# Graph attention and experts on one core: scan operands in PSUM, rank search respread over the rounds

### What does this kernel compute?

```python
def _L0_gnn_ref(x, edge, W, a_l, a_r):
    h = (x @ W).reshape(N, H, F)                        # 6250 x 4 x 64
    e = leaky_relu(h_l[row] + h_r[col], 0.2)            # one score per edge and head
    m = segment_max(e, row, N)
    ex = exp(e - m[row])
    att = ex / segment_sum(ex, row, N)[row]
    return segment_sum(att[:, :, None] * h[col], row, N)

x = x + _L0_gnn_ref(_layernorm(x), edge_index, ...)
x = x + _L0_ffn_ref(_layernorm(x), ...)  # attention by dst, top 2 of 4 experts, gelu
```

### What was edited?

Three places write the marks or the scores to PSUM before a scan reads them; the rounds of the search take 20, 20 and 8 steps in place of 16 each, the last round is written out, and part of the ranks' closing work is moved into it.

```diff
 # Spread.vector (second layer's starts): newrun copied to PSUM, 512 columns at a time
-        for h in range(HEADS):
-            q.step(v.tensor_tensor_scan(self.seed[:, :, h], self.runs.newrun[:, :], self.seed[:, :, h], -BIG, ALU.add, ALU.max))
-        q.wait()
+        for a in range(0, self.J, size):
+            q.step(v.tensor_copy(bank, self.runs.newrun[:, a:a + size]))
+            q.wait()
+            for h in range(HEADS):
+                seed = self.seed[:, a:a + size, h]
+                q.step(v.tensor_tensor_scan(seed, bank, seed, self.seed[:, a - 1:a, h] if a else -BIG, ALU.add, ALU.max))
+            q.wait()
 # Attend (second layer): the score lies in PSUM, the raw sum in drop
+        self.score = self.factor[:, 0, :, :]
-        q.step(v.tensor_tensor(self.score[:, :, :], self.own_edge[:, :, u * U:(u + 1) * U],
+        raw = self.drop[:, 0, :, :]
+        q.step(v.tensor_tensor(raw, self.own_edge[:, :, u * U:(u + 1) * U],
+        q.step(v.scalar_tensor_tensor(out=self.score, in0=raw, scalar=SLOPE, in1=raw, op0=ALU.mult, op1=ALU.max))
 # ChainRuns.fill_runs
+        newrun = self.att.psS[0][0:CHAINS, :, :].rearrange("p a b -> p (a b)")[:, 0:self.index.M]
+        q.step(v.tensor_copy(newrun, self.newrun))
-            q.step(v.tensor_tensor_scan(self.seeds[:, :, h], self.newrun, self.seeds[:, :, h], -BIG, ALU.add, ALU.max))
+            q.step(v.tensor_tensor_scan(self.seeds[:, :, h], newrun, self.seeds[:, :, h], -BIG, ALU.add, ALU.max))
 # ChainAttend (first layer): the score lies where TensorE put the gathered part
+        self.score = self.psE[0:WIDE, :, 0:LIVE]
-        v.tensor_tensor(self.score[:, :, :], self.own[z][:, :, :].rearrange("p l h -> p h l"), self.psE[0:WIDE, :, 0:LIVE], ALU.add)\
-            .then_inc(self.s_taken, 1)
+        raw = self.drop[:, :, 0:LIVE]
+        q.step(v.tensor_tensor(raw, self.own[z][:, :, :].rearrange("p l h -> p h l"), self.score, ALU.add))
-        v.wait_ge(self.s_taken, n(GROUPS, z + 2))
+        q.wait()
+        q.step(v.scalar_tensor_tensor(out=self.score, in0=raw, scalar=SLOPE, in1=raw, op0=ALU.mult, op1=ALU.max))
         ...
         q.step(v.tensor_copy(self.held[:, z, :], self.high[:, :, LIVE - 1]))
+        v.sem_inc(self.s_taken, 1)
         v.sem_inc(self.s_drop, 1)
 # the rounds
-            ahead, per_round = 1, 16
-            shares = [range(0, 8), range(8, per_round), range(0), range(0), range(0), range(0)]
+            ahead, per_round, at_last = 1, 20, 8
+            shares = [range(0, 8), range(8, 14), range(0), range(14, per_round), range(0), range(0)]
+            found_last = ahead + per_round * (rest - 1)
 # TensorE
-                    with pe.Fori(0, rest) as r:
+                    with pe.Fori(0, rest - 1) as r:
                     ...
-                    found2.ranks.end_rows(pe)
+                    for z in range(GROUPS):
+                        weights(n_last, z)
+                        if z == 0:
+                            for i in range(at_last):
+                                found2.ranks.rows(pe, found_last, found_last, i)
+                            found2.ranks.end_rows(pe)
+                        products(n_last, z)
+                        if z == 0:
+                            found2.ranks.nexts(pe, 0, 0, T)
 # VectorE
-                    with v.Fori(0, rest) as r:
+                    with v.Fori(0, rest - 1) as r:
                     ...
-                    found2.positions(v)
+                    for z in range(GROUPS):
+                        att.one_hots(v, n_last, z, ChainAttend.EARLY)
+                        att.scores(v, n_last, z)
+                        if z == 0:
+                            for i in range(at_last):
+                                found2.ranks.below(v, found_last, found_last, i)
+                        if z == 1:
+                            found2.positions(v)
+                        att.weigh_rows(v, n_last, z)
+                        if z == 0:
+                            found2.begin_positions(v)
```

More of the change, by code:

```diff
@@ L434, in end_rows @@
         self.count_past(pe)
-        self.nexts(pe, 0, 0, self.t.T)
     def bases(self, v):
@@ L542, in read, with begin_positions @@
         do(v.tensor_copy(x.patch_idx[:, :], next_row))
+    def begin_positions(self, v):
+        self.ranks.bases(v)
+        self.ranks.firsts(v, 0, self.ranks.t.T)
     def positions(self, v):
         x, t, q = self.index, self.ranks.t, self.q
-        self.ranks.bases(v)
-        self.ranks.firsts(v, 0, t.T)
         self.ranks.positions(v, 0, 0, t.T, x.start_idx)
@@ L600, in sync, with vector @@
         sp.dma_start(self.seed[:, :, :], self.starts.rearrange("(p j) h -> p j h", p=P)).then_inc(self.s_seed, 16)
-    def vector(self, v):
-        q = self.q
+    def vector(self, v, bank):
+        q, size = self.q, bank.shape[1]
         q.eng = v
@@ L633, in __init__ @@
         self.ring = [sb(f"ring{i}", [P, U, W]) for i in range(self.RING)]
-        self.score, self.high = sb("score", [P, HEADS, U]), [sb(f"high{i}", [P, HEADS, U + 1]) for i in range(2)]
+        self.high = [sb(f"high{i}", [P, HEADS, U + 1]) for i in range(2)]
         self.drop = sb("drop", [P, 2, HEADS, U])
         self.factor = ctx.enter_context(nc.psum_tensor(f"{tag}_factor", [P, 2, HEADS, U], F32))
+        self.score = self.factor[:, 0, :, :]
         self.s_rows = [sem(f"rows{i}") for i in range(self.RING)]
@@ L684, in scores @@
         q.wait()
-        q.step(v.scalar_tensor_tensor(out=self.score[:, :, :], in0=self.score[:, :, :], scalar=SLOPE,
-                                      in1=self.score[:, :, :], op0=ALU.mult, op1=ALU.max))
+        q.step(v.scalar_tensor_tensor(out=self.score, in0=raw, scalar=SLOPE, in1=raw, op0=ALU.mult, op1=ALU.max))
         q.wait()
@@ L1909 @@
 CHAINS = GROUPS * WIDE
-UNIT_STEPS = 30
+UNIT_STEPS = 31
 class ChainIndex:
@@ L2181, in __init__ @@
         self.own = [sb(f"own{z}", [WIDE, LIVE, HEADS]) for z in range(GROUPS)]
-        self.score, self.high = sb("score", [WIDE, HEADS, LIVE]), sb("high", [WIDE, HEADS, LIVE])
+        self.high = sb("high", [WIDE, HEADS, LIVE])
         self.ends = sb("ends", [WIDE, LIVE])
@@ L2396, in scores @@
         q.wait()
-        q.step(v.tensor_tensor(self.drop[:, :, 0:LIVE], self.score[:, :, :], self.both[:, HEADS:2 * HEADS, 0:LIVE],
+        q.step(v.tensor_tensor(self.drop[:, :, 0:LIVE], self.score, self.both[:, HEADS:2 * HEADS, 0:LIVE],
                                ALU.subtract))
@@ L2715, in gnn_moe_kernel @@
             rest = chains.steps - SHORT_ROUNDS - TURNING
-            ahead, per_round = 1, 16
-            shares = [range(0, 8), range(8, per_round), range(0), range(0), range(0), range(0)]
-            assert 2 * TURNING == LONG and ahead + per_round * rest == T
+            ahead, per_round, at_last = 1, 20, 8
+            shares = [range(0, 8), range(8, 14), range(0), range(14, per_round), range(0), range(0)]
+            found_last = ahead + per_round * (rest - 1)
+            assert 2 * TURNING == LONG and found_last + at_last == T
+            n_last = counter(0, chains.steps - 1)
             n0 = counter(0, 0)
@@ L2853, in _ @@
                                 found2.ranks.below(v, r * per_round + ahead, r * per_round + ahead, i)
-                        q.leave(rest)
-                    found2.positions(v)
+                        q.leave(rest - 1)
+                    for z in range(GROUPS):
[9 more added lines that the diff above has]
+                            found2.begin_positions(v)
         early.close()
@@ L2962, in _ @@
                             if i == FIRST_UNIT - 1:
-                                spread.vector(v)
+                                spread.vector(v, att.factor[:, :, :, :].rearrange("p a h u -> p (a h u)"))
                             if i in scored:
```

### Where does the old version spend its time?

How to read it: one execution, slowest core, us unless ns; L and a number is a source line. 1 busy time by engine, 2 the same in 40 slices (tenths; PEclk the granted TensorE clock), 3 DMA queues, 4 the chain that set the end, 5 groups by cost and what they waited for, 6 DMA issues and landing times. The chain is left out here.

```text
span 2600.8 us, 26571 instructions
## 1 busy us (share of the span) xinstructions
PE 1829.4 (70%) x7736; PEld 1419.5 (55%) x7740; DVE 1951.5 (75%) x3922; ACT 679.2 (26%) x1487; POOL 1685.7 (65%) x1747
## 2 busy tenths in 40 slices
PE   4621623555545454667567999999999899999638
PEld 3420202434434342334345778888888788888537
DVE  8888977999777888767676757766777666666747
ACT  7710001323222222133232521111211111121136
POOL 0000777777777777777754777777777777777460
PEclk9955866767777676888787889999999999999869
DMA  5121226657656666576667731222222222222567
GB/s 173 58 16 47 65 67 198 225 190 243 221 197 220 197 220 203 177 246 214 207 213 270 185 82 35 61 49 49 49 49 61 39 59 49 49 49 43 179 213 284
DMA packets 153243, 354.36 MB, mean 136 GB/s; under 512 B 55065, under 2 KB 95695, under 8 KB 143459
## 3 DMA queue, kind: packets, MB, share of 16 engines
q1 hardware_dynamic: 68161, 189.12, 20.4%
q0 software_dynamic: 68672, 120.59, 20.0%
q10 hardware_dynamic: 16324, 43.71, 4.4%
HBM read 180.24 MB, written 172.06 MB: 135 GB/s over the span
## 5 line engine op out<-in xcount | busy, mean ns | idle before, releaser
L649 POOL DMA_INDIRECT at_ring<-table,e_col x732 | 697.5, 953 | 223.1 <-issue 223.1
L2223 POOL DMA_INDIRECT at_ring<-table,at_idx x693 | 679.2, 980 | 211.1 <-issue 210.8
L2315 PE MATMUL at_psS<-at_ring,at_hot 128*128 128x260 f32 x1584 | 436.5, 439 | 94.5 <-DVEq L2421 87.2
L2315 PEld LDWEIGHTS at_psS<-at_ring,at_hot 128*128 128x128 f32 x1584 | 318.9, 218 | 203.7 <-issue 82.0
L1638 PE MATMUL ffn_psH<-xnT,ffn_space 128*128 (+1 forms) x896 | 362.6, 548 | 0.3 <-ACT ffn_space L1705 0.3
L919 DVE SCALAR_TENSOR_TENSOR pick_prod<-const_iota,pick_tile,pick_rows 128x400 f32<-128x400 f16 x292 | 171.0, 627 | 252.3 <-PE pick_rows L899 243.0
L2337 ACT ACTIVATE at_ring<-at_psS 128x520 f32<-128x520 f32 (+1 forms) x432 | 237.7, 567 | 465.2 <-PE at_psS L2315 465.0
L1651 PE MATMUL ffn_psY<-ffn_space 128*128 128x256 f32 x1568 | 358.8, 381 | 0.0
L1651 PEld LDWEIGHTS ffn_psY<-ffn_space 128*128 128x128 f32 x1568 | 299.5, 191 | 53.2 <-issue 13.4
L1705 ACT ACTIVATE ffn_space<-ffn_psH,ffn_b 128x448 f32<-128x448 f32 x224 | 129.7, 630 | 667.7 <-PE ffn_psH L1638 667.6
L1638 PEld LDWEIGHTS ffn_psH<-xnT,ffn_space 128*128 128x128 f32 x896 | 268.3, 311 | 47.7 <-issue 2.3
(11 more groups left out here) (438 smaller groups left out, 2557.4 us busy)
## 6 DMA issues: line engine op xcount, KB each, us to landing
at_sums<-at_ring SPq DMA_DIRECT2D x72, 1452.0 KB, 6.0
products<-ffn_space ACTq DMA_DIRECT2D x28, 512.0 KB
at_ring<-table,e_col POOLq DMA_INDIRECT x831
at_sums<-at_ring SPq DMA_DIRECT2D x16, 768.0 KB
late_space<-products SPq DMA_DIRECT2D x24, 512.0 KB, 6.3
at_ring<-table,at_idx POOLq DMA_INDIRECT x693
products<-ffn_space ACTq DMA_DIRECT2D x28, 384.0 KB
late_space<-products SPq DMA_DIRECT2D x24, 384.0 KB, 6.6
```

The lines of the kernel that those rows point to most:

```text
L649: g.indirect_dma_start(self.ring[z][:, k, 0:TW], None, self.table, bass.IndirectOffsetOnAxis(ap=self.runs.col[:, u * U + k:u * U + k + 1], ...
L2223: g.indirect_dma_start(self.ring[z][:, k, 0:self.TW], None, self.table, bass.IndirectOffsetOnAxis(ap=self.idx[:, z, k:k + 1], axis=0)).the ...
L2315: last = pe.matmul(self.psS[at % 2][:, k - lo, 0:TW], self.hot[:, b, k, :], rows[:, b * self.SUB + k, 0:TW], start=True, stop=True)
```

### How fast was the old version?

| what | value |
|---|---|
| median of 3 runs | 2603.76 us (2602.64 to 2607.0) |
| profiled execution, its own time | 2602.79 us |
| its span | 2600.8 us |
| VectorE busy | 1951.5 us (75%), 3922 instructions |
| TensorE busy | 1829.4 us (70%) |
| GpSimd busy | 1685.7 us (65%), almost all gathers |
| gathers of rounds 2 to 8, L2223 | 693 of 980 ns, and 0.3 us between two |
| rank search, L415 | 196 counts, mean 691 ns |
| store of a block of sums, 1452 KB | 6.0 us from issue to landing |

### What was predicted before the run?

The prediction took GpSimd's unbroken gathers as the bound: 3 us of possible gain against 1 to 2 us of copies and extra waits, so 1 us faster, 2602.5 us, with 2597 to 2608 in 8 of 10 cases.

### What happened to the run time?

Run time went down by 0.52%.

The changed kernel takes 2593.62 us (median of 5 runs, 2590.9 to 2596.61) where the kernel before takes 2603.78 us: a ratio of 0.9948, 95% interval 0.9937 to 0.9959, so 10 us or half a per cent faster. The prediction said 2602.5 us, and 2597 at the lowest.

A forecast was written before the change was run, and what follows sets the result against it.

The forecast's parts named there:

- no faster VectorE moves its last gather: Where the change acts, GpSimd's gathers never stop, the last issued at 1342.98 us; 2 to 3 us can be won.
- The scans' own speed: Scans: no row shows a PSUM operand halving their 2.2 ns per element; if it did, about 4 us won.
- The search is moved and not removed: Search rounds: a round of 20 delays later rounds by what the last round then saves, VectorE and TensorE being nearly serial.
- The closing work at the end: Stage's end: closing work ended at 1388.3 us, but last stores take 6 us to land; moving it gives almost nothing.
- The way to the other side: Two rounds of 20 searches delay a unit's stores until GpSimd waits for its slot: about 10 us, 2613 us; slower 0.12.

### Why was the prediction wrong?

**The main cause.** The kernel became 10 us faster (ratio 0.9948) because the gathers that GpSimd issues one after the other became shorter, and they set the pace of the second attention and, up to the search rounds, of the first. A gather is held up when VectorE meanwhile scans two operands in SBUF. Before, four seed scans of 2.26 us (the scans over the marks of a whole layer, one per head) made four gathers take 2.46, 1.86, 1.86 and 1.86 us; with the marks in PSUM the gathers took 0.94 to 0.95 us, and the scans 2.26 us as before. With the seed scans' marks back in SBUF, and all else as in the change, about 5 of the 10 us were lost (2598.95 us, ratio 0.9967), with 16-bit marks as with 32-bit ones (0.9969). The rest comes with the units' scores in PSUM: with the seed scans alone changed the kernel took 2598.85 us, with the units' scores moved too 2592.61 on the same chip, and the 693 gathers of rounds 2 to 8 took 673.8 us after the change where they took 679.2. With the scans' operands alone moved to PSUM, and the rank search as it had been, the kernel took 2592.61 us against 2607.06 for the kernel before on the same chip (0.9945); with only the search moved it took 2602.84 us (0.998).

**The step that failed: "no faster VectorE moves its last gather".** The prediction took the gather stream as a fixed clock, because GpSimd waits for no semaphore in it, and from that worked out a bound: the last unit's rows at 1348.7 us of the span, at most 2 to 3 us to be won, or 4 if PSUM halved the scans. GpSimd indeed waited for no semaphore, but the gathers themselves were stretched. The last gather of the stage moved from 1342.98 to 1334.24 us, and the last unit began at 1343.69, 5 us under the bound. The trace of before held the sign: most gathers took 0.95 us, but the mean was 1,021 ns in the first round, with gathers of 1.86 to 2.46 us beside the seed scans, and 980 ns in the other rounds. A stream that never waits but whose instructions vary in length may be waiting inside them.

**A rule that these rows bear on.** The Trainium skill's page SBUF — State Buffer, section "SBUF: two separate sides", has VectorE and GpSimd share a pair of SBUF ports under an exclusive lock: whoever starts first holds it for the whole instruction and the other is blocked, and a VectorE instruction with two SBUF inputs takes part in it only against a GpSimd instruction that reads SBUF. The gathers here take their row numbers from SBUF tiles. For the gathers the trace agrees: the held ones come 2.16 to 2.17 us apart, at the scans' pace of 2.2 us, and those beside the seed scans are free once the marks lie in PSUM. For the scans it shows no blocking: four took 8.78 us between held gathers and 8.77 beside free ones.

**The scans' own speed: right, and the conclusion from it wrong.** The prediction said that it saw no row in which a PSUM operand halves the scans. It does not: 2255 ns for 1,016 elements against 2257, and 451 ns for 127 against 457. But the only use that it saw for PSUM was the scan's own time, so with that gone it counted the copies as pure cost (one took 1.2 us) and no gain.

**The second stage was left out.** The prediction looked at the last round of the first layer. In the second attention the seed scans held up four gathers for 2.40, 1.88, 1.88 and 1.88 us, also gone after. But other gathers were then held by the units' sums over two SBUF tiles (six of about 1.5 us, one before), so the 732 gathers of that stage took 696.0 us where they took 697.5, a gain of 1.5 us in all. With only the two groups of seed scans changed, 2598.85 us were measured against 2607.06, 8.2 us less.

**The search is moved and not removed: right in sum.** From the first unit of the search rounds to the last unit's start the kernel took 333.6 us before and 333.0 after. Without the search part the other edits gave 0.9945, with it 0.9948. By itself, on the old scans, it gave 0.998 (0.997 to 0.9989), some 4 us that the prediction did not have; where they come from is not settled, since in that run's trace the last gathers of the two stages are issued later than before (1343.46 and 2447.12 us against 1342.98 and 2443.77), and the next stage begins 0.1 us earlier.

**The closing work at the end: right.** The ranks' closing work ended at 1326.96 us in place of 1388.33, and it changed nothing at the stage's end: the next stage's first gather came 42.9 us after the last unit's start before (1393.65 - 1350.72) and 43.3 us after it now (1387.02 - 1343.69). From the issue of the stage's last transfer to the next stage's first load it was 7.6 us before and 7.5 after, which fits that these transfers end the stage.

**The way to the other side did not come.** Two rounds of 20 searches were to hold a unit's stores until GpSimd has to wait for its slot. The changed kernel's gathers show only issue gaps of 0.3 us before them, as before.

**What stays open.** In the profiled executions 8.4 of 11.9 us are there at the last gather of the second stage (2443.77 before, 2435.34 after). The other 3.5 us lie behind it; no run isolates them, and the medians of the timed runs differ by 10.2 us only. For the units' scores no run changes the place alone: that they held gathers as the seed scans did is argued from the traces.

### What carries over to other kernels?

Where GpSimd issues gathers without a pause and they set the pace, look at how long each one takes and at what VectorE does beside the long ones: here a scan over two SBUF operands cost the stream 0.9 to 1.5 us per gather while nothing in the waits showed it. Busy time of VectorE, which did not set the end, was not free. Moving one of the two operands to PSUM, even at the price of a copy of 1.2 us and with no faster scan, gave the time back. Before a stream is taken as a fixed bound, compare its mean with its common duration. That gives a ceiling and not the gain: 980 against 950 ns over 693 gathers is some 20 us, and the change got 5.4 of them. About 14 us lie, in both kernels, on gathers that overlap the sort's instructions with two SBUF operands, which no run changed.

### What did the runs show of the hardware?

- Only the gathers pay. Four seed scans took 8.78 us with held gathers beside them and 8.77, with one operand in PSUM, beside free ones.
- A 32-bit copy of the marks in SBUF holds the gathers as the 16-bit one does (1.86 us each), and the whole kernel with it took 2599.08 us against 2606.67, ratio 0.9969.
- Four scans back to back let one gather through per scan, so the stream goes at the pace of the scans (2.17 us per gather instead of 1.25) and does not stop for all four.
- The seed scans took as long with one operand in PSUM: 2255 ns for 1,016 elements against 2257.
